# Products that nobody reads, in three gaps of TensorE in a four-layer graph kernel

### Which function is being tuned?

```python
x = _layernorm(x + _L0_gnn_ref(x, adj, L0_gnn_W))            # mean over neighbours, relu
x = _layernorm(x + _L1_gnn_ref(x, adj, Wq, bq, Wk, bk, Wv, bv))  # adj * exp(q k^T), row-normalised, times v
x = _layernorm(x + _L2_gnn_ref(x, nodemask, adj, adj, W_qkv, W_out, b_out))  # 8 heads of 64
x = _layernorm(x + _L3_gnn_ref(x, adj, Wv, bv, aw, ab, Wk, bk))  # three hops by a learned transition
...
# the third hop layer
H = H + Xk @ Wk[k] + bk[k]
Xk = jnp.einsum('bij,bjd->bid', transition, Xk)
...
return jax.nn.relu(H)
```

### What was edited?

A helper `warm(name, count)` issues `count` products of 128x512 from the weights `Wm` into the bank of the step that comes next. Nothing reads them: each starts its bank afresh, and so does the step behind them. It is called in three places, each behind a wait for the last reader of that bank: 9 products ahead of `aPV1(1)`, 4 ahead of `kXT(31)`, 11 ahead of `kXT(32)`. The other lines of the diff are the same calls broken differently.

```diff
+            def warm(name, count):
+
+                for _ in range(count):
+                    pe.matmul(bank_of(name)[:], Wm[0][:, 0, 0:128], Wm[0][:, 0], start=True, stop=True)
+
...
-            pe.wait_ge(S["aVlo"], 1); pe.wait_ge(S["aPlo"], 1); do_aPV1(1); do_aPV0(1, edge=True)
...
+            pe.wait_ge(S["aEx"], 1); warm("aPV1", 9); pe.wait_ge(S["aVlo"], 1); pe.wait_ge(S["aPlo"], 1); do_aPV1(1)
...
-            pe.wait_ge(S["ev1"], 32); do_T10(32); do_kXT(31); pe.wait_ge(S["eT10"], 32)
+            pe.wait_ge(S["ev1"], 32); do_T10(32); pe.wait_ge(S["kH1"], 30); warm("kXT", 4); do_kXT(31); pe.wait_ge(S["eT10"], 32)
...
-            do_kT(31); do_y010(31); do_Ty1(31); do_Ty0(31); do_TT1(31); do_TT0(31); do_kXT(32); do_y20(32); do_y21(32); do_ksj(32)
...
+            do_kT(31); do_y010(31); do_Ty1(31); do_Ty0(31); do_TT1(31); do_TT0(31); pe.wait_ge(S["kH1"], 31); warm("kXT", 11)
+            do_kXT(32); do_y20(32); do_y21(32); do_ksj(32); do_y011(32); do_kT(32); do_y010(32); do_Ty1(32); do_Ty0(32)
```

More of the change, by code:

```diff
@@ L707, in _ @@
             pe.wait_ge(S["aGT"], 1); do_aS(1); pe.wait_ge(S["mH1"], 2); pe.wait_ge(S["mXlo"], 3); do_mW0(3); do_mW1(3, edge=True)
-            pe.wait_ge(S["aVlo"], 1); pe.wait_ge(S["aPlo"], 1); do_aPV1(1); do_aPV0(1, edge=True)
[L709 to L714, removed]
+            pe.wait_ge(S["aEx"], 1); warm("aPV1", 9); pe.wait_ge(S["aVlo"], 1); pe.wait_ge(S["aPlo"], 1); do_aPV1(1)
+            do_aPV0(1, edge=True); pe.wait_ge(S["edge_dve"], EDGE["mN", 2]); do_aXT(2); do_mA0(3); pe.wait_ge(S["mL1"], 3)
+            do_mA1(3); do_aG(2, edge=True); pe.wait_ge(S["aXf"], 2); do_aV(2); pe.wait_ge(S["mH1"], 3); pe.wait_ge(S["mXlo"], 4)
+            do_mW0(4); do_x2T(1); do_mW1(4, edge=True); pe.wait_ge(S["hXlo"], 1); do_aS(2)
+            pe.wait_ge(S["weights_pool"], WEIGHT["loK"]); do_k0(1); pe.wait_ge(S["mAlo"], 4); do_mA0(4)
+            pe.wait_ge(S["weights_pool"], WEIGHT["loK"]); do_k1(1, edge=True); pe.wait_ge(S["mL1"], 4); do_mA1(4)
+            pe.wait_ge(S["weights_pool"], WEIGHT["loQ"]); do_q1(1); pe.wait_ge(S["aPlo"], 2); do_aPV1(2); do_aPV0(2, edge=True)
+            pe.wait_ge(S["weights_pool"], WEIGHT["loQ"]); pe.wait_ge(S["mH1"], 4); do_q0(1)
             pe.wait_ge(S["weights_pool"], WEIGHT["loW"]); do_v1(1); do_S0(1); do_S1(1)
@@ L782, in _ @@
             do_kT(30); do_out0(31); do_Ty1(30); do_Ty0(30); do_v1(32); do_TT1(30); do_TT0(30); do_v0(32, edge=True); do_T00(32)
-            pe.wait_ge(S["ev1"], 32); do_T10(32); do_kXT(31); pe.wait_ge(S["eT10"], 32)
+            pe.wait_ge(S["ev1"], 32); do_T10(32); pe.wait_ge(S["kH1"], 30); warm("kXT", 4); do_kXT(31); pe.wait_ge(S["eT10"], 32)
             pe.wait_ge(S["edge_dve"], EDGE["M01", 32]); do_T01(32, edge=True); pe.wait_ge(S["kXlo"], 31); do_y21(31); do_y20(31)
             pe.wait_ge(S["eT01"], 32); do_T11(32); do_PV0(32); do_PV1(32); do_ksj(31); do_y011(31); do_out1(32); do_out0(32)
-            do_kT(31); do_y010(31); do_Ty1(31); do_Ty0(31); do_TT1(31); do_TT0(31); do_kXT(32); do_y20(32); do_y21(32); do_ksj(32)
-            do_y011(32); do_kT(32); do_y010(32); do_Ty1(32); do_Ty0(32); do_TT1(32); do_TT0(32)
+            do_kT(31); do_y010(31); do_Ty1(31); do_Ty0(31); do_TT1(31); do_TT0(31); pe.wait_ge(S["kH1"], 31); warm("kXT", 11)
+            do_kXT(32); do_y20(32); do_y21(32); do_ksj(32); do_y011(32); do_kT(32); do_y010(32); do_Ty1(32); do_Ty0(32)
+            do_TT1(32); do_TT0(32)
         @block.scalar
```

### What does the profiler show before the change?

The page is one execution under the profiler, slowest core; times in us unless marked ns, Lnnn a source line. Parts: engine busy times, 40 slices in busy tenths (PEclk is TensorE's granted clock), DMA queues, the critical chain, the costliest instruction groups (busy, mean ns, idle before and its releaser), DMA issues.

```text
span 1113.7 us, 27418 instructions
## 1 busy us (share of the span) xinstructions
PE 1078.4 (97%) x8808; PEld 997.3 (90%) x8808; DVE 946.2 (85%) x3791; ACT 764.1 (69%) x2383; POOL 469.1 (42%) x755
## 2 busy tenths in 40 slices
PE   7799999999999999999999999999999999999993
PEld 5699999999999999999999999999999999999983
DVE  4889988988888988888988888898888898988864
ACT  4567777766767777677777677677677777667662
POOL 3654344445444344434344534444534444353211
PEclk9899999999999999999999999999999999999997
DMA  6311121111111111111111111111111110000001
GB/s 221 97 42 32 40 58 38 48 48 34 35 42 34 48 48 34 34 42 34 48 48 34 46 31 43 39 48 43 39 33 39 39 48 12 25 27 26 16 15 33
DMA packets 53684, 48.57 MB, mean 44 GB/s; under 512 B 13328, under 2 KB 49040, under 8 KB 53648
## 3 DMA queue, kind: packets, MB, share of 16 engines
q1 hardware_dynamic: 53648, 48.14, 14.5%
HBM read 39.73 MB, written 8.39 MB: 43 GB/s over the span
## 4 chain that ended last, share of the span: by engine, by line
PE 93%; DVE 3%; DMA 1%; ACT 1%; issue 1%; SPq 0%; POOL 0%; ACTq 0%; DVEq 0%; POOLq 0%
PE bank L428 23%; PE bank L430 22%; PE bank L429 22%; PE bank L510 6%; PE bank L526 5%; PE bank L517 5%; PE bank L478 4%; PE bank L587 3%; PE bank L692 1%; PE bank L698 1%; DMA x<-in_x 1%; DMA vec_in<-in_columns 1%; SPq L180 0%; DMA x0T<-in_x_T 0%; DVE work L1271 0%
## 5 line engine op out<-in xcount | busy, mean ns | idle before, releaser
L796 ACT ACTIVATE work<-bank 128x512 f32<-128x512 f32 x256 | 149.8, 600 | 69.3 <-PE bank L517 46.5
L428 PE MATMUL bank<-xT_h_hi,Wqkv_hi 128*128 128x256 f32 x512 | 146.8, 287 | 0.0
L429 PE MATMUL bank<-xT_h_lo,Wqkv_hi 128*128 128x256 f32 x512 | 144.2, 282 | 0.0
L430 PE MATMUL bank<-xT_h_hi,Wqkv_lo 128*128 128x256 f32 x512 | 143.8, 281 | 0.0
L359 POOL TENSOR_TENSOR x2b<-x,bout_bc 128x512 f32<-128x512 f32 x32 | 41.6, 1300 | 222.8 <-DVE h_h L1298 222.7
L429 PEld LDWEIGHTS bank<-xT_h_lo,Wqkv_hi 128*128 128x128 f32 x512 | 96.5, 188 | 0.0
L428 PEld LDWEIGHTS bank<-xT_h_hi,Wqkv_hi 128*128 128x128 f32 x512 | 96.5, 188 | 0.0
L430 PEld LDWEIGHTS bank<-xT_h_hi,Wqkv_lo 128*128 128x128 f32 x512 | 96.3, 188 | 0.0
L428 PE MATMUL bank<-Wy_hi,xT_k_hi 128*128 128x258 f32 (+1 forms) x256 | 93.3, 365 | 2.5 <-DVE xT_k_lo L1319 1.4
L429 PE MATMUL bank<-Wy_lo,xT_k_hi 128*128 128x258 f32 (+1 forms) x256 | 88.1, 344 | 0.0
L430 PE MATMUL bank<-Wy_hi,xT_k_lo 128*128 128x258 f32 (+1 forms) x256 | 88.1, 344 | 0.0
(11 more groups left out here) (213 smaller groups left out, 3966.1 us busy)
## 6 DMA issues: line engine op xcount, KB each, us to landing
x0T<-in_x_T SPq DMA_DIRECT2D x32, 256.0 KB, 2.6
x<-in_x SPq DMA_DIRECT2D x32, 256.0 KB, 2.7
adj<-in_adj_rows SPq DMA_DIRECT2D x64, 128.0 KB, 2.1
out<-y SPq DMA_DIRECT2D x32, 256.0 KB, 2.3
adj0T<-in_adj_T SPq DMA_DIRECT2D x32, 128.0 KB, 2.0
adj1T<-in_adj_T SPq DMA_DIRECT2D x32, 128.0 KB, 2.0
work<-in_L_gnn_W_qkv SPq DMA_DIRECT2D x1, 1536.0 KB, 8.8
mrow<-in_nodemask SPq DMA_DIRECT2D x32, 32.0 KB, 2.5
```

The lines of the kernel that those rows point to most:

```text
L428: pe.matmul(o, lhs[0], rhs[0], start=first, stop=False, skip_group_check=skip)
L429: pe.matmul(o, lhs[0], rhs[1], start=False, stop=False, skip_group_check=skip)
L430: return pe.matmul(o, lhs[1], rhs[0], start=False, stop=last, skip_group_check=skip)
L796: return act.activation(dst, src, ACT.Copy)
```

### How long did it take before?

| what | value |
| --- | --- |
| time, median of 3 runs | 1113.02 us (1112.73 to 1114.36) |
| profiled execution: its own time, its span | 1115.77 us, 1113.7 us |
| TensorE (PE) busy | 1078.4 us, 97% of the span |
| VectorE (DVE), ScalarE (ACT), GpSimd (POOL) busy | 946.2, 764.1, 469.1 us |
| mean granted TensorE clock | 0.988 of full speed |
| start to start of two products of 128x512 at the full clock (33.06 and 33.29 us) | 0.23 us |
| chain that ended last | PE 93%, DVE 3%, DMA 1%, ACT 1%, issue 1% |

### Did it help?

New time over old: 0.9979, so close to no change.

The kernel with the fills takes 1111.88 us (median of 22 runs, 1110.92 to 1114.49), the kernel before, run beside it, 1115.22 us (22 runs, 1111.89 to 1118.11). The ratio is 0.9979, 95% interval 0.9972 to 0.9986, which is 2.3 us of 1115.22 (1.6 to 3.1). The medians themselves lie 3.34 us apart, the means 2.56 us. The forecast was 1109.2 us, 8 times in 10 between 1107.0 and 1111.8.

A forecast was written before the change was run, and what follows sets the result against it. The prediction took PE to wait for another engine in three gaps, then work at half clock. Savings of 1.0, 1.3 and 1.7 us sum to 4.0 off 1113.0; it forecast 1109.2 us, 8 times in 10 between 1107.0 and 1111.8.

The forecast's parts named there:

- the mechanism that the prediction named: In three PE gaps, 24 fill products of 512 columns keep the clock at full, so work that ran at half takes half its time.
- the run-in: Gap of 3.21 us ahead of the first pair's aPV: PE could save up to 2.9 us, 1.0 us carried to the end.
- the miss that the prediction had named: First gap keeps 1.1 us idle behind its fill and the clock falls all the same, leaving 1110.0 us; no separate chance given.
- The last gap: Gap of 3.92 us ahead of kXT(32): kXT and the 12 products behind it run faster, saving 1.7 us.
- The second gap: Gap of 1.18 us ahead of kXT(31): 3.4 us at half clock would give 1.7, less fixed product tails, 1.3 us.
- a gain of over 0.2%: Whole kernel: faster by over 0.2%, chance 0.77; within 0.2%, 0.18; slower, 0.05.
- The other side: Fill ahead of kXT(32) runs at half clock, 11 products in 4.7 us, delaying kXT(32) by 1.8 us: 1114.8 us; slower 0.05.

### Why was the prediction wrong in size?

**The cause of the gain.** kXT(31) and kXT(32) are the transposes with which the last two pairs enter the last layer; TensorE stands idle ahead of each. The kernel got 0.21% faster (ratio 0.9979, interval 0.9972 to 0.9986) because the products in the two run-out gaps keep TensorE busy, so that its clock stays at the upper level, 1.00 in the records, from kXT(31) to its last product. The traces show 2.65 us less from kXT(31) to the end: 42.69 us before, 40.04 us with the fills. With the same products at the same places cut to 8 columns, the clock fell to half again and the kernel took 1115.72 us beside 1115.94. This is the mechanism that the prediction named, and its direction was right. The Trainium skill, TensorE: Matmul & The Clock Gate, Part 1, says that "the default state is throttled, and activity releases the throttle"; as far as activity goes the fills of 512 and of 8 columns agree, with 1.00 against 0.50 over the products behind kXT(32).

**The step that failed: the run-in, 1.0 us forecast, nothing measured.** The prediction held that PE would save up to 2.9 us behind its first gap and that 1.0 us of it would reach the end. With the run-in fill alone the kernel took 1115.50 us beside 1115.57 (interval from 1.0 us less to 1.5 us more), and without it the two others gave the whole gain (1112.09 beside 1115.57). In the profile of the change the clock fell from 38 to 45 us all the same, after the 1.54 us that stayed idle behind the fill: the miss that the prediction had named. But that was not the reason. With 13 products instead of 9 and three more in the two short gaps behind, the clock stayed at 1.00 through the run-in, and so it did in two profiles with the 9 products, where only 0.73 and 0.78 us stayed idle behind them. In those three PE got no further: from aG(2), early in the stretch that had run at half clock, to S0(1), the first scores of the third layer, it took 18.55 to 18.58 us, and 18.58 us before the change. At full clock PE waited 1.43 us for VectorE's `xT_h_lo` and 0.90 us for GpSimd's `adjm_lo` instead (the run with 13 products), and the time was that of the full change (ratio 0.9974 against 0.9979). VectorE, busy 3.93 of 4.00 us from 42 to 46 us, gave the result for which GpSimd waits at the same moment as before, 47.83 against 47.81 us, and GpSimd then needed 1.70 us for `adjm_lo` instead of 0.93. The prediction had seen that VectorE is busy throughout and cut the saving from 2.9 us to 1.0; nothing of it was left.

**The last gap, 1.7 us forecast, 1.1 measured.** kXT(32) shortened from 1.12 to 0.66 us as forecast, and the 12 products behind it took 1.74 us from the first start to the last end instead of 2.95. That is 0.46 + 1.21 = 1.67 us, the forecast size (whose own parts, 0.46 and 1.4 us, add up to 1.86 and not to 1.7). But the step after them, ksj(32), waits for a copy that ScalarE makes behind a 1.08 us output of the pair before. At half clock the products ended as that output did (the copy began at 1096.83 us, the output had begun at 1095.82); at full clock they ended at 1092.74 us, and the copy of their result had to wait until 1093.30 us. PE's wait ahead of ksj(32) grew from 0.94 to 1.45 us:

```profile
1097.72 0.71 PE L692 MATMUL bank<-identity,ks 128*128 128x128 f32 x4 [0.94 <-DVE ks L1327]
```

That line is of the kernel before. With the copy put ahead of the output, kXT(32) to the end shortened from 21.27 to 20.67 us, which is 1.72 us less than the 22.39 us before the change. So what the prediction left out here is the engine between the products and their reader.

**The second gap, 1.3 us forecast, 1.5 measured.** kXT(31) to kXT(32) went from 20.30 to 18.77 us in the two traces, and all four profiles with both run-out fills have 18.77 to 18.79 us. With the last fill alone, however, one execution showed the clock at 1.00 behind kXT(31) with no fill there, and by the times that kernel gained as much (ratio 0.9972) as the one with both run-out fills (0.9971). So on the mean of many executions this term may be less, and how much the second fill brings is not shown.

**The absolute time.** The range ended at 1111.8 us and the median is 1111.88 us. It was built on 1113.02 us, the median of three runs before; the 22 runs beside the change have 1115.22 us. From the old base the 2.3 us gained would have led to 1110.7 us, inside the range, but the forecast gain would still have been too large. The terms add up to 4.0 us and so to 1109.0 us; the 1109.2 us of the forecast is not their sum. Of a gain of over 0.2%, which the prediction held for likely, the measured 0.21% (0.14 to 0.28%) decides nothing.

**The other side, and where it showed.** The prediction named a fill that itself runs at half clock and delays kXT(32). With the last fill alone this was seen: 11 products took 4.38 us instead of 2.79, and kXT(32) came 1.39 us later behind the start of the fill.

### What carries over to other kernels?

Before filling a gap to hold TensorE's clock, read who paces the stretch behind it: where VectorE is busy all through and its results come at the same time whatever PE does, a faster PE only waits longer. Here the same stretch of the run-in took 18.58 us with TensorE at half clock in it and 18.55 us at full clock. A fill pays where the products behind it lie on a chain of single dependences, as in a run-out; then look next at what the other engines do between the products and their readers, since work that was hidden behind the slow products comes out. One profile shows one fall of the clock, not the usual one, so the gain of a fill is read from many runs.

### What did the hardware show that was not expected?

The clock does not fall at a fixed place in the program. With the two run-out fills alone it was back at full during 42 to 46 us (0.98 in the records), in the kernel before at 0.53. With the 9 products of the run-in fill it fell behind them in two profiles, where 1.54 and 1.36 us then stayed idle, and held at 1.00 in two others, with 0.78 and 0.73 us. Behind kXT(31) it fell before the change, and in one run without a fill there it did not. The Trainium skill, TensorE: Matmul & The Clock Gate, Part 1, calls the count of slow products at a kernel's start "run-variable"; in these traces the place of the falls inside the kernel varied as well.

The runs of the kernel before spread over 6.2 us (1111.89 to 1118.11) and those with the fills over 3.6 us (1110.92 to 1114.49). The time goes with the clock: of 28 further runs of the kernel before, the four with the highest mean clock, 0.991, have spans of 1111.5 to 1113.8 us, and the five with at most 0.985 have 1114.4 to 1116.7 us. That the fills narrow the spread because they hold the clock is argued from this, not shown.

Products of 8 columns are not short in proportion: 11 of them took 1.39 us where 11 of 512 columns took 2.79 us, and the clock fell behind them nonetheless.
